# Weighted sums two in a row at every fourth step, statistics spread over steps, weights prepared one stage earlier

### What is the reference?

```python
# layer 0: x = x + ssm_attention(...); x = x + bit_ffn(layernorm(x))
# layer 1, attention (16 heads of 16 features, 512 queries and keys):
q, k, v = (split_heads(t @ W + b) for each of query = layernorm(x), key = value = context)
scores = einsum('bhqd,bhkd->bhqk', q, k) / 16
out = einsum('bhqk,bhkd->bhqd', softmax(scores), v)
x = x + transpose(out @ Wo + bo)
# layer 1, feed-forward: 64 experts, top 6 of each token, capacity 256
up = einsum('ecd,edh->ech', x_disp, w_up); h = silu(g) * v
out_r = einsum('ech,ehd->ecd', h, w_down); x = x + shared + weighted sum of the chosen
```

### Which lines change?

In attention both sets of weighted sums of a unit are issued after the unit's fourth step (before, one after every second step), and the first set of the last unit at the batch's last step. The projections move by a step or so, and the addition of the output (`w`), its statistics (`p`) and their moments (`e`) become three tasks at three steps. For the first batch, query and key of the same half are stored and loaded before those of the other half. The stage `attention_weights` is gone: its loads, transposes, bias product and statistics now stand in `bit_ffn`, and the transposed weights live in `WT`, a buffer that serves as scratch earlier. The weights of every fourth expert are loaded during routing and kept.

```diff
-    SIDE = {0: ("l0", "v0"), 1: ("o0", "a0"), 2: ("v1", "g3", "n0"), 3: ("a1",), 4: ("q0", "d0"), 5: ("Q0",), 7: ("q1",), 8: ("Q1", "t0"),
-            9: ("s0",), 10: ("k0",), 11: ("K0",), 12: ("u0",), 13: ("k1", "g0"), 14: ("K1",), 18: ("r0",), 20: ("y0",), 21: ("w0", "g1"),
-            23: ("y1",), 24: ("w1",), 29: ("g2",)}
+    SIDE = {0: ("l0", "v0"), 1: ("o0", "a0"), 2: ("g3", "n0"), 3: ("v1",), 4: ("a1", "d0"), 5: ("q0",), 6: ("Q0",), 8: ("q1",),
+            9: ("Q1", "t0"), 10: ("s0",), 11: ("k0",), 12: ("K0",), 13: ("u0",), 14: ("k1", "g0"), 15: ("K1",), 18: ("r0",), 20: ("y0",),
+            21: ("w0", "g1"), 22: ("p0",), 23: ("y1", "e0"), 24: ("w1",), 25: ("p1",), 26: ("e1",), 29: ("g2",)}
...
-            for i in range(4):
-                store(0, i, i + 1, 16 * (i + 1))
-            load(0, 0)
-            load(0, 1)
+            for half in range(2):
+                for i in (2 * half, 2 * half + 1):
+                    store(0, i, i + 1, 16 * (i + 1), paired=True)
+                load(0, half)
...
                     nc.vector.scalar_tensor_tensor(x, pmisc[:, :], bo[:, j:j + 1], x, ALU.add, ALU.add).then_inc(S["x_done"], 1)
+                elif kind == "p":
                     dve.wait_ge(S["x_done"], CT * b + j + 1)
-                    norm.tile_stats(dve, CT * b + j, CT * b + j)
+                    norm.tile_sums(dve, CT * b + j)
+                elif kind == "e":
+                    norm.tile_moments(dve, CT * b + j, CT * b + j)
...
                 if kind == "l":
-                    av(b, s, U - 1, 0)
                     av(b, s, U - 1, 1)
...
-                if h % 2 == 1 and u > 0:
-                    av(b, s, u - 1, h // 2)
+                if h == GH - 1 and u > 0:
+                    av(b, s, u - 1, 0)
+                    av(b, s, u - 1, 1)
+                if n == STEPS - 1:
+                    av(b, s, u, 0)
...
# bit_ffn, VectorE, in body(n, s) between maximum(n, s, 1) and product(n, s, 2), and at the end
+                if type(n) is not int or n >= 2:
+                    stats(n - 2)
...
+            stats(NT - 2)
             back(NT - 1, 1)
+            stats(NT - 1)
+            norm.finish_vector(dve)
...
# bit_ffn, TensorE, after the loop
+            pe.wait_ge(raw_in, 64)
+            for i in range(4):
+                pe.wait_ge(S["vg_free"], 2 + 4 * NT - 1 + i % 2)
+                for k in range(CT):
+                    for o in range(CT):
+                        ins = nc.tensor.transpose(pw[i][:, k, o * P:(o + 1) * P], raw[:, i, o, k * P:(k + 1) * P], ident[:, :])
+                ins.then_inc(turn_done, 1)
             h_in(NT - 1, 1)
...
# route, SyncE, ahead of the stores of the shared expert's result
+            for i in range(KEPT):
+                sp.dma_start(wu0[:, i, :, :], a["L1_ffn_w_up"][KEEP * i].rearrange("(k p) h -> p k h", p=P)).then_inc(S["kept"], 16)
+                sp.dma_start(wd0[:, i, :], a["L1_ffn_w_down"][KEEP * i]).then_inc(S["kept"], 16)
```

More of the change, by code:

```diff
@@ L273, with ssm_attention @@
 WC = W1C + W2C
-def ssm_attention(nc, kpad, qT, cT, arena, gv, wo, tern, sums_out, scales):
+def ssm_attention(nc, kpad, qT, cT, arena, gv, wo, tern, sums_out, scales, scratch):
     NB4 = LT * B
@@ L284, in ssm_attention @@
         spill = st.sb("spill", [P, 2, B, WRAPPED])
-        wf, wqf = st.sb("wf", [P, 2, 4, L]), st.sb("wqf", [P, 4 * L])
-        wq, wide = wqf[:, :].bitcast(BF16).rearrange("p (s i d) -> p s i d", s=2, i=4), wqf[:, 0:WC * P]
+        wf, wqf = st.sb("wf", [P, 2, 4, L]), scratch[:, :, :, :].rearrange("p i k o -> p (i k o)")
+        wq, wide = wqf.bitcast(BF16).rearrange("p (s i d) -> p s i d", s=2, i=4), wqf[:, 0:WC * P]
         sums, tot, rs = st.sb("sums", [P, WC]), st.sb("tot", [P, 2]), st.sb("rs", [P, 2])
@@ L528, in _, with transpose_out @@
             add(H0 - 1, LT - 1)
-def transpose_out(nc, x, qT, X, ident, identb, tern, w1T, w2T, norm):
+def transpose_out(nc, x, qT, X, ident, identb, tern, w1T, w2T, scratch, norm):
     XS = 4
@@ L536, in transpose_out @@
         norm = norm(st)
-        xin, wq = st.sb("xin", [P, XS, CT, L]), st.sb("wq", [P, 2, 4, L], BF16)
+        xin = st.sb("xin", [P, XS, CT, L])
+        wq = scratch[:, :, :, :].rearrange("p i k o -> p (i k o)").bitcast(BF16).rearrange("p (s i d) -> p s i d", s=2, i=4)
         pt = [st.ps(f"pt{i}", [P, L]) for i in range(2 * CT)]
@@ L634, in tile_stats, with tile_sums @@
     def tile_stats(self, dve, n, count, group=1):
+        self.tile_sums(dve, n, group)
+        self.tile_moments(dve, n, count, group)
+    def tile_sums(self, dve, n, group=1):
         v = self.nc.vector
@@ L640, in tile_stats, with tile_moments @@
         i.then_inc(self.tiles, 1)
+    def tile_moments(self, dve, n, count, group=1):
+        v = self.nc.vector
         dve.wait_ge(self.tiles, self.STEPS * count + 1)
@@ L683, in next_id, with bit_ffn @@
     return next(_ids)
-def bit_ffn(nc, X, mean, rstd, residual, norm_w, w1T, s1, w2T, s2, identb, rows, side):
+def bit_ffn(nc, a, X, mean, rstd, residual, w1T, s1, w2T, s2, ident, identb, rows, side, WT, biases):
+    norm_w = a["L0_ffn_norm_w"]
+    bq, bk, bo = biases
     HT = F2 // P
@@ L707, in bit_ffn @@
         blank, blank_made, blanked = st.sb("blank", [P, ROW]), st.sem("blank_made"), st.sem("blanked")
+        raw, bv = st.sb("raw", [P, 4, CT, C]), st.sb("bv", [P, CT])
+        raw_in, b_in, turn_done, turned, pb_done, bo_done = (st.sem(n) for n in "raw_in b_in turn_done turned pb_done bo_done".split())
+        norm = Norm(nc, st, X, mean, rstd)
+        pw = [p[:, :].rearrange("p (k o) -> p k o", k=CT) for p in (*pg, *pv)]
+        pb = px[:, 0, 0:2 * CT].bitcast(F32)
         block = st.block()
@@ L722, in _ @@
             sp.dma_start(g[:, :], norm_w.rearrange("(a n) -> a n", a=1).broadcast_to([P, L])).then_inc(S["g_loaded"], 16)
+            for i, n in enumerate(("Wq", "Wk", "Wv", "Wo")):
+                sp.dma_start(raw[:, i, :, :], a["L1_xattn_" + n].rearrange("(t p) f -> p t f", p=P)).then_inc(raw_in, 16)
+            for t, n in ((bq, "bq"), (bk, "bk"), (bo, "bo"), (bv, "bv")):
+                for j in range(CT):
+                    sp.dma_start(t[:, j:j + 1], a["L1_xattn_" + n][j * P:(j + 1) * P].rearrange("(p a) -> p a", a=1)).then_inc(b_in, 16)
             sp.wait_ge(blank_made, 2)
@@ L729, in _ @@
             sp.wait_ge(blanked, 16 * 9)
+            sp.wait_ge(b_in, 16 * 4 * CT)
         @block.vector
@@ L782, in back, with stats @@
                 nc.vector.scalar_tensor_tensor(at(X, n), po[:, :], c2[:, s:s + 1], at(X, n), ALU.mult, ALU.add).then_inc(S["x_done"], 1)
+            def stats(n):
+                dve.wait_ge(S["x_done"], n + 2)
+                norm.tile_stats(dve, n, n)
             def body(n, s):
@@ L811, in _ @@
             back(NT - 2, 0)
+            stats(NT - 2)
             back(NT - 1, 1)
+            stats(NT - 1)
+            norm.finish_vector(dve)
+            dve.wait_ge(pb_done, 1)
+            nc.vector.tensor_tensor(bo[:, :], bo[:, :], pb, ALU.add).then_inc(bo_done, 1)
+            dve.wait_ge(bo_done, 1)
         @block.gpsimd
@@ L898, in _ @@
             loop(act, body)
+            for i in range(4):
+                act.wait_ge(turn_done, i + 1)
+                nc.scalar.copy(WT[:, i, :, :], pw[i]).then_inc(turned, 1)
             h_out(NT - 1, 1)
+            norm.finish_scalar(act)
         @block.tensor
@@ L968, in _ @@
                 down(NT - 1, 1, half)
+            pe.wait_ge(turned, 4)
+            pe.wait_ge(b_in, 16 * 4 * CT)
+            for o in range(CT):
+                for k in range(CT):
+                    ins = nc.tensor.matmul(pb[:, o:o + 1], WT[:, 3, k, o * P:(o + 1) * P], bv[:, k:k + 1], start=(k == 0), stop=(k == CT - 1))
+            ins.then_inc(pb_done, 1)
 H1 = 16
@@ L1063, in batch_of, with paired, place @@
         return BATCH.get(t, BATCH.get(t[0]))
+    def paired(b):
+        return type(b) is int and b == 0
+    def place(b, kind, j):
+        key = int(kind in "kK")
+        return 2 * j + key if paired(b) else 2 * key + j
     with Stage(nc, "att") as st:
@@ L1146, in context, with store @@
                 sp.dma_start(cx[:, :, :], ctx[bass.ds(b, 1), :, :].rearrange("a (t p) l -> p (a t) l", p=P)).then_inc(S["cx_loaded"], 16)
-            def store(s, i, ready, done):
-                w, t = i // 2, i % 2
+            def store(s, i, ready, done, paired=False):
+                t, w = (i // 2, i % 2) if paired else (i % 2, i // 2)
                 sp.wait_ge(S["split"], ready)
-                sp.dma_start(scr[s, w, :, t * P:(t + 1) * P, :].rearrange("r p l -> p r l"), prt[:, t, :, :]).then_inc(S["stored"], 16)
+                sp.dma_start(scr[s, w, :, t * P:(t + 1) * P, :].rearrange("r p l -> p r l"), prt[:, i % 2, :, :]).then_inc(S["stored"], 16)
                 sp.wait_ge(S["stored"], done)
@@ L1211, in task @@
                 if kind == "n":
-                    wait(dve, S["qk_mm"], 4 * b - 2)
```

(61 more changed lines are left out.)

4 lines of the change are left out of this document (2 added, 2 removed).

### Where does the old version spend its time?

How to read it: one execution, slowest core, us unless ns; L and a number is a source line. 1 busy time by engine, 2 the same in 40 slices (tenths; PEclk the granted TensorE clock), 3 DMA queues, 4 the chain that set the end, 5 groups by cost and what they waited for, 6 DMA issues and landing times. The chain is left out here.

```text
span 2939.6 us, 38781 instructions
## 1 busy us (share of the span) xinstructions
PE 2358.2 (80%) x10792; PEld 1127.5 (38%) x10792; DVE 1763.1 (60%) x3696; ACT 1176.8 (40%) x1618; POOL 1240.5 (42%) x1737
## 2 busy tenths in 40 slices
PE   5999975888888369999999999999885675489882
PEld 4766654344444112222222222222223443255551
DVE  7999997666665666666666666666632344144441
ACT  5323513444434115555555555555562111133230
POOL 3777760344343112333333333333212777455552
PEclk9999997999999669999999999999997677699996
DMA  6433507970000166555555555555511652599997
GB/s 243 131 106 116 166 23 261 311 262 0 0 0 0 47 98 99 104 105 104 109 105 107 102 102 102 106 103 102 95 35 56 250 207 96 147 278 284 274 265 151
DMA packets 255873, 385.84 MB, mean 131 GB/s; under 512 B 36707, under 2 KB 144739, under 8 KB 253712
## 3 DMA queue, kind: packets, MB, share of 16 engines
q1 hardware_dynamic: 205520, 276.78, 37.6%
q0 software_dynamic: 50240, 107.80, 14.7%
HBM read 215.49 MB, written 202.10 MB: 142 GB/s over the span
## 5 line engine op out<-in xcount | busy, mean ns | idle before, releaser
L1234 DVE TENSOR_REDUCE att_mx<-att_pm 128x1 f32<-128x512 f32 x1024 | 641.8, 684 | 410.8 <-PE att_pm L1430 404.5
L1349 ACT ACTIVATE att_pT<-att_pex 128x1024 f32<-128x1024 f32 x512 | 525.1, 1028 | 466.9 <-PE att_pex L1464 466.7
L1430 PE MATMUL att_pm<-att_ks,att_qs 96*128 96x512 bf16 x1024 | 404.8, 396 | 80.3 <-DVE att_mx L1234 39.9
L1464 PE MATMUL att_pex<-att_qs,att_ks 99*128 99x512 bf16 x1024 | 386.9, 385 | 4.6 <-DMA att_qs<-att_mrow 2.8
L448 PE MATMUL ssm_y<-arena 128*128 128x288 f32 x1280 | 325.9, 413 | 37.6 <-POOL arena L390 16.8
L1263 POOL TENSOR_TENSOR att_pad<-att_zero 128x1 f32<-128x1 f32 x112 | 21.4, 191 | 674.1 <-ACT att_on L1322 556.2
L1430 PEld LDWEIGHTS att_pm<-att_ks,att_qs 96*128 96x128 bf16 x1024 | 99.6, 97 | 493.5 <-DVE att_mx L1234 417.0
L448 PEld LDWEIGHTS ssm_y<-arena 128*128 128x128 f32 x1280 | 241.4, 192 | 121.8 <-POOL arena L390 21.3
L1447 PE MATMUL att_pav<-att_pT,att_va 128*32 128x512 f32 x2048 | 272.2, 608 | 15.7 <-ACT att_on L1322 13.9
L1560 POOL DMA_INDIRECT slot_rows<-route_xr,route_target x192 | 186.9, 974 | 96.2 <-issue 56.8
L865 ACT ACTIVATE ffn_th<-ffn_pg,ffn_cc 128x512 f32<-128x512 f32 x128 | 88.0, 687 | 246.1 <-PE ffn_pv L917 246.1
(11 more groups left out here) (249 smaller groups left out, 3830.8 us busy)
## 6 DMA issues: line engine op xcount, KB each, us to landing
slot_rows<-ffn_blank SPq DMA_DIRECT2D x8, 4616.0 KB, 43.1
moe_xg<-slot_rows SPq DMA_DIRECT2D x64, 577.0 KB, 11.1
qk_parts<-att_prt SPq DMA_DIRECT2D x64, 384.0 KB, 2.5
att_qs<-qk_parts SPq DMA_DIRECT2D x192, 128.0 KB, 4.6
att_ks<-qk_parts SPq DMA_DIRECT2D x192, 128.0 KB, 7.7
ssm_wf<-in_L_ffn_w_gv SPq DMA_DIRECT2D x16, 1024.0 KB, 6.8
weighted<-att_on POOLq DMA_DIRECT2D x64, 256.0 KB, 4.8
moe_wu<-in_L_ffn_w_up SPq DMA_DIRECT2D x64, 256.0 KB, 6.7
```

The source lines that it names most:

```text
L1234: nc.vector.tensor_reduce(mx[:, c:c + 1], pm[c % 2][:, :], AX.X, ALU.max).then_inc(S["mx_out"], 1)
L1349: nc.scalar.activation(pT[:, u % 2, h, :, :], pex[h % 2][:, :, :], ACT.Exp, scale=SCALE).then_inc(S["ex_out"], 1)
L1430: nc.tensor.matmul(pm[c % 2][:, :], qs[0:KS, s, j, q * P:(q + 1) * P], ks[0:KS, s, j, :], start=True, stop=True).then_inc(S["mx_mm"], 1)
L1464: mm = nc.tensor.matmul(pex[h % 2][:, k, :], ks[0:KS + PARTS, s, GH * (u // 2) + h, key * P:(key + 1) * P], qs[0:KS + PARTS, s, GH * (u // ...
```

### How fast was the old version?

| | before |
|---|---|
| time, median of 3 | 2945.09 us (2943.82 to 2953.09) |
| profiled execution: its own time / span | 2941.27 us / 2939.6 us |
| TensorE (PE) busy | 2358.2 us, 80% |
| VectorE (DVE) busy | 1763.1 us, 60% |
| ScalarE (ACT) busy | 1176.8 us, 40% |
| GpSimd (POOL) busy | 1240.5 us, 42% |
| 1252 to 2200 us (attention): PE / DVE / ACT busy | 853.5 / 589.2 / 530.0 us of 948 |
| 2560 to 2940 us (experts): PE busy, DMA share | 292.1 us of 380, 1.02 |

### What was predicted before the run?

In attention TensorE was taken as busiest, paced by VectorE's row maxima through two PSUM buffers. Gains of 30 + 11 + 6 + 37 = 84 us gave 2861 us, between 2822 and 2899, with chance 0.94 of faster by over 0.3%.

### Did it help?

Run time went down by 2.4%.

The changed kernel takes 2871.81 us, median of 4 runs (2870.10 to 2883.96), against 2944.45 us before (2943.26 to 2953.09, the three runs above and one more). The ratio of the times is 0.9756, with a 95% interval of 0.9723 to 0.9789: 72.6 us less.

A forecast was written before the change was run, and what follows sets the result against it.

The forecast's parts named there:

- The weights stage: Between feed-forward and attention: removing the separate weights-and-statistics stage, some 37 us, gains 30 us after 7 us for a longer tail.
- a longer tail: End of the feed-forward stage: transposes and the last statistics lengthen it by an estimated 7 us.
- The start of attention: Start of attention: TensorE waits 15.05 us for stacked keys; storing and loading the first half's query and key first gains 11 us.
- The expert weights: Experts: TensorE waits 5.5 us for weights; keeping a quarter of them gains about 6 us, added loads landing under routing scatter.
- The attention loop: Attention batches: later sums and value projection stop waiting for copies, statistics are spread; about 2.5 us a batch, 37 in all.
- two waits that would vanish: Attention, over 12.8 batches: waits for the copy of the previous result, 11.2 us, and the value projection's copy, 11.6 us, disappear.
- the spread statistics: Attention loop: spreading the statistics may save 1 us a batch.
- the sums in a row: Attention loop: eight chunks without sums make VectorE the limit and stalls longer, one entry into narrow tiles is saved; even for TensorE.
- The named way to slower: Attention: VectorE drains both buffers, then idles 0.9 us through the second set, eight times a batch; 115 us lost, giving 3013 us.
- A first explanation: Attention loop, a follow-up's theory: its 31.7 us gain comes from removed TensorE waits; single sets about 14 us slower, 2886 us.

### Why was the prediction right, and where its parts were wrong?

The main causes, outright: the change wins by two parts that have nothing to do with the order of the weighted sums. Taking the separate weights-and-statistics stage out is worth 32.9 us: with that stage alone put back the kernel takes 2904.70 us in place of 2871.81. Spreading the output addition and its statistics over three steps is worth 27.6 us in the changed kernel (2899.43 us with them in one task) and 33.0 us where the sums stand single, one set after every second step (2890.34 against 2857.34 us). The sums two in a row ("pairs"), the change's headline, cost 14.5 us: with single sets and all else changed the kernel takes 2857.34 us, the fastest of all. (By the ratios to the kernel before, these four differences are 30, 22, 30 and 18 us.)

The prediction said 2861 us, between 2822 and 2899; measured are 2871.81 us. The total and the direction were right, the total in part by luck, since the largest term was put together from the wrong parts. Its sum was 84 us, in four terms:

- The weights stage, "30 us": right. The stretch from the feed-forward's last output to attention's first normalised tile shrank by 33.8 us, from 39.4 to 5.6, and the run with the stage back says 32.9. The term set 7 us aside for a longer tail; the trace shows that the weight transposes end while TensorE still waits 1.46 us for GpSimd, and the statistics in the loop fall into VectorE's waits for the SiLU, which fell from 155.6 to 121.3 us in the page.
- The start of attention, "11 us": right, 9.7 us. The wait for the keys fell from 15.05 to 5.37 us. The gain does not hang on the weights stage: with that stage back the stretch to the first row maximum still takes 32.3 us.
- The expert weights, "6 us": right, 7.7 us, and TensorE's 5.5 us behind that DMA are gone. The added loads cost nothing under the routing scatter, whose stretch takes 274.4 us after 274.8. No run undid this part or the one before; both rest on the traces of before and after.
- The attention loop, "37 us": right in size, 31.7 us, wrong in its make-up, and this is the step that failed. It put 22.8 us over 12.8 batches to two waits that would vanish (the copy of the previous result, 11.2 us, and the copy of the first half of the values, 11.6 us) and 1 us a batch to the spread statistics. That is 2.8 us a batch and some 42 in 15 batches, where it wrote 2.5 and 37. Both waits did vanish. But with single sets the new places of the projections, which remove the wait for the values, bring 6.9 us of the loop and 5.6 us of the time, which is within the scatter, and the order that removes the wait for the copy loses time on the whole. It mis-sized the statistics: with single sets they bring 2.1 us a batch (32.2 us of loop over 15 batches), since the 0.74 and 1.49 us for which TensorE stood behind VectorE's two tasks shrink to one 0.45 us.

The prediction called the sums in a row even for TensorE. That was right at full clock and wrong in the time. In the loop the two orders differ by 6.7 us, about the 6.9 us more that TensorE lost at half clock; batches without a fall of the clock take 69.5 to 69.8 us with pairs and 69.3 to 69.5 with single sets. Most of the rest stands in the last batch, which the prediction left out: it takes 80.7 us in place of 74.2 with single sets, and 3.3 us of that are ScalarE's waits for TensorE ahead of exponentials (17.7 against 14.4 us), as no chunk matmuls fill that batch.

The named way to slower, VectorE idling through the second set, is there in kind: in the changed kernel's loop TensorE waits 31.3 us for row maxima, with single sets 5.9 us. Pairs also add 12.3 us of waits for the loaded maxima (13.1 against 0.8). But single sets bring back 16.0 us for the copy of the previous result, 13.0 us ahead of the transposes of the maxima and 1.3 us in small gaps. So pairs cost some 7 us of waits in the loop, where 115 us were feared for the whole attention. An entry fewer is worth 0.07 us by the period of four steps (6.55 in place of 6.62 us), and a batch has eight runs of sums in place of fifteen; that saves some 7 us in the loop, an estimate, and so the two cancel at full clock.

A first explanation, formed from the two traces alone, also fell: that the loop's gain came from the waits that pairs and places remove. It looked at which waits vanished between before and after, and overlooked that the waits for row maxima, 32.9 before and 31.3 us after, were equal only because one part of the change raised them and another cut them.

The clock carries a share that no sum of waits contains. With pairs and the statistics in one task TensorE stands 2.14 us behind VectorE once a batch, and the granted clock then falls to 0.50, 1.2 GHz; 31.9 us of full-speed time are lost in that loop against 9.7 in the changed kernel, so 22.2 of the 31.3 us that this loop is longer are clock. The Trainium skill, on the page "TensorE: Matmul & The Clock Gate", section "A second HAM failure mode: psum-queue depth-cycling", tells of a kernel that cycled through its PSUM banks and paused so often for a little between groups of matmuls that the clock swung between its two levels. The trace agrees in part: a fall to 0.50 follows pauses of 0.60 and 0.62 us in four batches of the changed kernel, and none follows the same pauses in eight others.

### What carries over to other kernels?

Where one engine feeds another through two buffers, a small task on the consumer stalls the producer only beyond what its slack covers: cut such a task into pieces no longer than the slack and put one into each step, before touching the order of the large work. When a change bundles several parts, undo them one at a time: equal waits before and after can be two parts that cancel, and the part in the headline can be the one that costs. And look at the last round of a pipelined loop, where the work that hid a longer block is no longer there.

### What did the runs show of the hardware?

In one batch of the changed kernel TensorE waited 0.60 and 0.62 us behind row maxima, up to 1383.57 and 1385.39 us. The stretch of 2 us with the second of these waits, and the one after it (length; PE, PEld, DVE, ACT, POOL busy; granted clock, DMA share, GB/s):

```profile
1384.00:1386.00 2.00, 1.38 (x5) 0.30 (x5) 1.74 (x7) 1.06 (x2) 0.00 (x0) 0.90 0.00 0
1386.00:1388.00 2.00, 2.00 (x11) 0.51 (x14) 1.27 (x2) 0.83 (x1) 0.00 (x0) 0.50 0.00 0
```

The clock falls to 0.50 although TensorE is busy throughout the second. The same waits stand in 12 of its 15 batches; the drop follows in 4 of them and makes the batch 1.6 us longer (69.6 to 71.2), and what decides it stays open.

Short pauses of TensorE were dearer than their length. One pause of 2.14 us was followed by matmuls at half clock, four of them taking 3.44 us in place of 1.88; pauses of 0.74 and 1.49 us, 7 us apart, were followed by a lower clock in only 3 of 15 batches, in the kernel with single sets and the statistics in one task. Repeated runs of one kernel scatter with the same quantity: with pairs and the statistics in one task the run with a mean granted clock of 0.925 took 2889.71 us and the one with 0.919 took 2904.73 us.

Sixteen matmuls into 32-column tiles in a row take 1.92 us, eight take 1.07, so one entry fewer saves 0.22 us by these lengths. The period of four steps got only 0.07 us shorter with it (6.62 to 6.55 us): there was little to save.
